# The gated delta rule on one core: values activated one iteration ahead, norm products and projections placed between the levels of the triangular inverse

### What is the reference?

```python
mixed = lax.conv_general_dilated(mixed, conv_w, ...)          # 4 taps, per channel
mixed = jax.nn.silu(mixed).transpose(0, 2, 1)
...
q = _l2norm(q); k = _l2norm(k)
def step(state, ts):
    q_t, k_t, v_t, g_t, b_t = ts
    state = state * g_t[..., None, None]
    kv_mem = jnp.einsum('bhk,bhkv->bhv', k_t, state)
    delta = b_t[..., None] * (v_t - kv_mem)
    state = state + jnp.einsum('bhk,bhv->bhkv', k_t, delta)
    o_t = jnp.einsum('bhk,bhkv->bhv', q_t, state)
    return (state, o_t)
_, core = lax.scan(step, state0, (qs, ks_, vs, ge, bs_))
core = core * lax.rsqrt(jnp.mean(core * core, axis=-1, keepdims=True) + EPS)
core = core * (1.0 + norm_w) * jax.nn.silu(z)
return jnp.einsum('bsv,hv->bsh', core, W_out)
```

### What was edited?

Four things move, and the amount of work stays the same. ScalarE applies silu to the two value groups (2 and 3) at the end of the turn before, ahead of the last two squarings, and VectorE's convolution steps 6 to 11 come earlier. On TensorE, the W products of the level 32 stand back to back, the key norms come before the X products of that level, projection job 6 comes between its two X products and job 7 between the two W products of the level 64. The query norms (TensorE and ScalarE) move from the end of the turn to the place before the X products of the level 64; on ScalarE job 7 is copied and group 1 activated before the last negation. The products of the level 16 wait for half as many copies as before. PSUM banks are dealt out anew for this, with `sqo_done` counting one turn ahead, and the transposes of the values wait for the squaring that last read their bank.

```diff
--- before.py
+++ after.py
...
         T_AT = [[3, 6], [7, 8]]
-        WB, XB = [0, 4], [2, 6]
+        WB, XB = [6, 4], [0, 2]
+        DB, OB = [6, 4, 0, 2], [1, 3, 5, 7]
         CSTEPS = CONV_T * PAD
...
         FB = ZB + YB
-        SB, QB = 5, [1, 3]
+        SB, QB = 3, [5, 7]
...
-                    pool.wait_ge(sqo_done, i * NG + g + 1)
+                    pool.wait_ge(sqo_done, (i + 1) * NG + g + 1)
                     if g:
...
+            act.sem_inc(sqo_done, NG)
             copy_projected(0, range(2 * CONV_T))
...
             row_exponents(0)
+            silu(0, 2)
+            silu(0, 3)
...
             def body(i, last):
-                silu(i, 2)
-                silu(i, 3)
-
                 act.wait_ge(n_done, i * NG + NG)
...
                     negate(2 + c, w32[:, half_units(c), :], units(c, 2 * BLK))
-                    if not last:
-                        copy_projected(i + 1, [6 + c])
-                for c in range(CH):
-                    negate(4 + c, w64[P // 2:, half_units(c), :], units(c, P // 2)[P // 2:])
                 if not last:
+                    copy_projected(i + 1, [6])
+                negate(4, w64[P // 2:, half_units(0), :], units(0, P // 2)[P // 2:])
+                if not last:
+                    copy_projected(i + 1, [7])
                     silu(i + 1, 1)
+                negate(5, w64[P // 2:, half_units(1), :], units(1, P // 2)[P // 2:])
+                if not last:
                     log_norms(i + 1)
                     exponents(i + 1, 0)
+                    query_norms(i + 1)
                 for v in range(VPK):
                     act.wait_ge(s1_mm, i * VPK + v + 1)
-                    act.copy(s1[:, v, :, :].rearrange("p b n -> p (b n)"), ps[:, 2 * v, :]).then_inc(s1_done, 1)
+                    act.copy(s1[:, v, :, :].rearrange("p b n -> p (b n)"), ps[:, DB[v], :]).then_inc(s1_done, 1)
...
                             act.wait_ge(h_done, (i + 1) * NG + g + 1)
-                            act.activation(sqo[:, g, :, :].rearrange("p b n -> p (b n)"), ps[:, 2 * g + 1, :],
+                            act.activation(sqo[:, g, :, :].rearrange("p b n -> p (b n)"), ps[:, OB[g], :],
                                            ACT.Square).then_inc(sqo_done, 1)
...
                     exponents(i + 1, 1)
-                    query_norms(i + 1)
                     row_exponents(i + 1)
+                    silu(i + 1, 2)
+                    silu(i + 1, 3)
                 square_outputs(1)
...
                 pe.wait_ge(sq_done, n * 2 + 2)
+                pe.wait_ge(proj_copied, n * 4 * CONV_T + 14)
                 for half in range(2):
...
                 for g, (v, c) in enumerate(GC):
+                    pe.wait_ge(sqo_done, i * NG + g + 1)
                     for b in range(B):
...
                         project_next(j)
-                    pe.wait_ge(proj_copied, (i + 1) * 4 * CONV_T + 2 * CONV_T)
+                    pe.wait_ge(proj_copied, (i + 1) * 4 * CONV_T + CONV_T)
                 else:
...
                 project_next(4)
+                if not last:
+                    pe.wait_ge(proj_copied, (i + 1) * 4 * CONV_T + 2 * CONV_T)
                 pe.wait_ge(ubd_in, i * 8 * NBLK + 8 * NBLK)
...
                     mm.then_inc(w_mm, 1)
-                    project_next(6 + c)
+                if not last:
+                    pe.wait_ge(proj_copied, (i + 1) * 4 * CONV_T + 3 * CONV_T)
+                    key_norms(i + 1)
                 for c in range(CH):
...
                     mm.then_inc(x_mm, 1)
-                if not last:
-                    pe.wait_ge(proj_copied, (i + 1) * 4 * CONV_T + 3 * CONV_T)
-                    key_norms(i + 1)
+                    if c == 0:
+                        project_next(6)
                 for c in range(CH):
...
                     mm.then_inc(w_mm, 1)
+                    if c == 0:
+                        project_next(7)
+                if not last:
+                    query_norms(i + 1)
                 for c in range(CH):
...
                     for b in range(B):
-                        mm = pe.matmul(ps[:, 2 * g, b * P:(b + 1) * P], u128[:, g * B + b, :], vtok[:, g, b, :],
+                        mm = pe.matmul(ps[:, DB[g], b * P:(b + 1) * P], u128[:, g * B + b, :], vtok[:, g, b, :],
                                          start=True, stop=True)
...
                     pe.wait_ge(proj_copied, (i + 1) * 4 * CONV_T + 4 * CONV_T)
+                    pe.wait_ge(lnk_done, i + 2)
                 for g in range(VPK):
...
                     for b in range(B):
-                        mm = pe.matmul(ps[:, 2 * g, b * P:(b + 1) * P], kw[:, g, b, :], dl[:, g, b, :],
+                        mm = pe.matmul(ps[:, DB[g], b * P:(b + 1) * P], kw[:, g, b, :], dl[:, g, b, :],
                                          start=True, stop=True)
...
                     for b in range(B):
-                        mm = pe.matmul(ps[:, 2 * g + 1, b * P:(b + 1) * P], dl[:, g, b, :], pr[:, g, b, :],
+                        mm = pe.matmul(ps[:, OB[g], b * P:(b + 1) * P], dl[:, g, b, :], pr[:, g, b, :],
                                          start=True, stop=True)
...
                     for b in range(B):
-                        mm = pe.matmul(ps[:, 2 * g, b * P:(b + 1) * P], k1[:, b, :], s1[:, v, b, :],
+                        mm = pe.matmul(ps[:, DB[g], b * P:(b + 1) * P], k1[:, b, :], s1[:, v, b, :],
                                          start=True, stop=True)
...
                     for b in range(B):
-                        mm = pe.matmul(ps[:, 2 * g, b * P:(b + 1) * P], u128[:, g * B + b, :], vtok[:, g, b, :],
+                        mm = pe.matmul(ps[:, DB[g], b * P:(b + 1) * P], u128[:, g * B + b, :], vtok[:, g, b, :],
                                          start=True, stop=True)
...
                 if not last:
-                    pe.wait_ge(sqo_done, i * NG + VPK)
-                    query_norms(i + 1)
-                    pe.wait_ge(lnk_done, i + 2)
+                    pe.wait_ge(lnq_done, (i + 1) * 2 + 2)
                 for v in range(VPK):
...
                     for b in range(B):
-                        pe.matmul(ps[:, 2 * g + 1, b * P:(b + 1) * P], dl[:, g, b, :], pr[:, g, b, :],
+                        pe.matmul(ps[:, OB[g], b * P:(b + 1) * P], dl[:, g, b, :], pr[:, g, b, :],
                                   start=True, stop=False)
-                        mm = pe.matmul(ps[:, 2 * g + 1, b * P:(b + 1) * P], s1[:, v, b, :], qg[:, v, b, :],
+                        mm = pe.matmul(ps[:, OB[g], b * P:(b + 1) * P], s1[:, v, b, :], qg[:, v, b, :],
                                          start=False, stop=True)
...
             pe.wait_ge(h_done, (NKH + 1) * NG)
-            pe.wait_ge(sqo_done, NKH * NG)
+            pe.wait_ge(sqo_done, (NKH + 1) * NG)
             output(NKH)
...
                     turn_block(c, 0, 32, 32, 0)
+                convolve_next(6, 7, 8)
                 for c in range(CH):
...
                     dve.wait_ge(dl_mm, i * NG + g + 1)
-                    dve.tensor_copy(dl[:, g, :, :].rearrange("p b n -> p (b n)"), ps[:, 2 * g, :]).then_inc(dl_done, 1)
+                    dve.tensor_copy(dl[:, g, :, :].rearrange("p b n -> p (b n)"), ps[:, DB[g], :]).then_inc(dl_done, 1)
...
                     dve.scalar_tensor_tensor(
-                        h[:, g, :, :], banked(2 * g + 1), normw[:, v:v + 1],
+                        h[:, g, :, :], banked(OB[g]), normw[:, v:v + 1],
                         by_batch(sz[:, v, :])[:, :, c * P:(c + 1) * P], ALU.mult, ALU.mult).then_inc(h_done, 1)
...
-                convolve_next(6, 7)
+                convolve_next(9, 10)
                 dve.wait_ge(normw_picked, i + 1)
...
                     for b in range(B):
-                        dve.scalar_tensor_tensor(vtok[:, g, b, :], ps[:, 2 * g, b * P:(b + 1) * P],
+                        dve.scalar_tensor_tensor(vtok[:, g, b, :], ps[:, DB[g], b * P:(b + 1) * P],
                                                  negc[:, b, v:v + 1], vtok[:, g, b, :], ALU.mult, ALU.add
                                                  ).then_inc(r_done, 1)
-                convolve_next(8)
                 for v in range(VPK):
...
                     dve.wait_ge(dl_mm, i * NG + g + 1)
-                    dve.tensor_copy(dl[:, g, :, :].rearrange("p b n -> p (b n)"), ps[:, 2 * g, :]).then_inc(dl_done, 1)
-                convolve_next(9, 10)
+                    dve.tensor_copy(dl[:, g, :, :].rearrange("p b n -> p (b n)"), ps[:, DB[g], :]).then_inc(dl_done, 1)
+                convolve_next(11)
                 scale_output(2)
                 scale_output(3)
-                convolve_next(11)
```

### What does the profiler show before the change?

The page is one execution under the profiler, slowest core; times in us unless marked ns, Lnnn a source line. Parts: engine busy times, 40 slices in busy tenths (PEclk is TensorE's granted clock), DMA queues, the critical chain, the costliest instruction groups (busy, mean ns, idle before and its releaser), DMA issues. The chain is left out here.

```text
span 1872.2 us, 32460 instructions
## 1 busy us (share of the span) xinstructions
PE 1613.1 (86%) x11226; PEld 1229.2 (66%) x11226; DVE 1154.6 (62%) x2648; ACT 842.9 (45%) x1882; POOL 393.9 (21%) x326
## 2 busy tenths in 40 slices
PE   6799999999999999999999998777578989888863
PEld 3576776776876876876776767746457757755542
DVE  4767877778778678778778677532233323366674
ACT  3554554554554554545645644121115534635531
POOL 3312322312313223223213212170010110021000
PEclk8789989889889889889889899788779999988886
DMA  2112102112112112112012021000300000020001
GB/s 89 46 18 62 45 16 62 39 22 62 39 22 62 39 22 62 39 22 62 24 37 58 9 56 23 1 34 12 145 1 1 0 0 0 0 82 1 1 1 70
DMA packets 125035, 65.03 MB, mean 35 GB/s; under 512 B 107168, under 2 KB 112416, under 8 KB 122176
## 3 DMA queue, kind: packets, MB, share of 16 engines
q1 hardware_dynamic: 89888, 61.33, 11.1%
q10 hardware_dynamic: 35104, 3.15, 1.4%
HBM read 56.98 MB, written 7.47 MB: 34 GB/s over the span
## 5 line engine op out<-in xcount | busy, mean ns | idle before, releaser
L903 DVE SCALAR_TENSOR_TENSOR d_act_t<-d_raw,d_taps,d_act_t 128x1024 f32<-128x1024 f32 x192 | 255.6, 1339 | 5.8 <-ACT d_act_t L496 2.4
L629 PE MATMUL d_ps<-x_feat,d_w 128*128 128x512 f32 x512 | 243.1, 614 | 1.0 <-DVE d_g_rows L877 1.0
L629 PEld LDWEIGHTS d_ps<-x_feat,d_w 128*128 128x128 f32 x512 | 93.7, 192 | 99.5 <-issue 95.0
L436 POOL TENSOR_TENSOR d_raw<-d_act_t 128x1024 f32<-128x1024 f32 x32 | 62.5, 1954 | 437.9 <-ACT d_act_t L501 437.9
L468 POOL TENSOR_TENSOR d_sqsum<-d_sqsum,d_sqo 128x512 f32<-128x512 f32 x64 | 89.6, 1401 | 268.8 <-ACT d_sqo L604 266.2
L493 ACT COPY d_raw<-d_ps 128x512 f32<-128x512 f32 x128 | 75.2, 588 | 132.6 <-PE d_ps L629 130.6
L673 PE MATMUL d_ps<-d_wo,d_dl 128*128 128x256 f32 x544 | 120.3, 379 | 1.6 <-ACT d_sqo L604 1.6
L561 ACT ACTIVATE d_sz<-d_ps 128x512 f32<-128x512 f32 x64 | 40.0, 625 | 178.5 <-PE d_ps L629 178.5
L629 PE MATMUL d_ps<-x_feat,d_wz 128*128 128x512 f32 x256 | 119.0, 598 | 0.0
L673 PEld LDWEIGHTS d_ps<-d_wo,d_dl 128*128 128x128 f32 x544 | 103.3, 190 | 22.6 <-issue 8.9
L430 POOL TENSOR_TENSOR d_e<-d_gb,d_future 128x512 f32<-128x512 f32 x64 | 82.4, 1318 | 163.1 <-DMA d_gb<-d_rows 149.4
(11 more groups left out here) (294 smaller groups left out, 3624.1 us busy)
## 6 DMA issues: line engine op xcount, KB each, us to landing
d_gb<-d_rows SPq DMA_DIRECT2D x16, 1024.0 KB, 5.3
d_w<-in_w SPq DMA_DIRECT2D x16, 512.0 KB, 3.4
d_wo<-in_wout SPq DMA_DIRECT2D x17, 256.0 KB, 2.8
d_wz<-in_wz SPq DMA_DIRECT2D x16, 256.0 KB, 2.8
d_blocks_u<-d_inv SPq DMA_DIRECT2D x16, 256.0 KB, 2.0
d_nblk<-d_blocks_n SPq DMA_DIRECT2D x16, 128.0 KB, 2.0
d_u<-d_blocks_u SPq DMA_DIRECT2D x128, 16.0 KB, 2.4
m_wqn<-in_m_wqn SPq DMA_DIRECT2D x1, 2048.0 KB, 9.6
```

The lines of the kernel that those rows point to most:

```text
L629: last = pe.matmul(out, weights[:, k, f * P:(f + 1) * P], x.feat[:, k, half * 512:(half + 1) * 512], start=k == 0, stop=k == KT - 1)
L903: dve.scalar_tensor_tensor(acc, raw[:, f, :, k:k + S], taps[:, f * TAPS + k:f * TAPS + k + 1], acc, ALU.mult, ALU.add).then_inc(conv_step, 1)
```

### How long did it take before?

| | before |
|---|---|
| median of the timed runs | 1879.38 us |
| profiled execution, own time | 1873.99 us |
| its span | 1872.2 us, granted TensorE clock 0.88 of full |
| busy over the span | TensorE 86%, VectorE 62%, ScalarE 45%, GpSimd 21% |
| loop over the heads | about 71.7 us a turn (the same instruction, line 493, starts at 599.94 and at 671.62 us) |
| in one turn (566 to 637.4 us) | TensorE busy 66.92 us, VectorE 53.41 us, ScalarE 36.66 us |
| one half projection | L629, four instructions, 1.98 us in the timeline |
| copy of one half out of PSUM | L493 and L496, 588 and 694 ns |

### What was expected?

The heads' loop was taken as bound by TensorE in program order. Per turn, 3.5 + 3.5 - 5.5 = 1.5 us gained, less 3 to 5 for half clock: 2 to 3 us longer, about 35 us over 15 turns; 1914 us, range 1868 to 1948.

### Did it help?

Run time went up by 4.3%.

| | before | after |
|---|---|---|
| median | 1874.66 us (4 runs, 1869.67 to 1880.53) | 1954.0 us (4 runs, 1951.5 to 1961.65) |
| ratio | | 1.0429, 95% interval 1.0379 to 1.0478 |
| span, granted clock | 1872.2 us, 0.88 | 1949.6 us, 0.86 |
| one turn of the loop, mean of 15 | 71.92 us | 77.03 us |
| TensorE without work in those 15 turns | 70.8 us | 102.1 us |

The change made the kernel 79 us slower. A turn is counted from one transpose of the keys to the next: line 685 before, started first at 60.5 and last at 1139.3 us, and line 691 after, at 59.5 and 1214.9 us. Those 15 turns hold 76.6 of the 77.4 us between the spans, and what lies outside them differs by 0.8 us.

A forecast was written before the change was run, and what follows sets the result against it.

The forecast's parts named there:

- silu one turn ahead wins: At the turn's start, value transposes no longer wait 2.57 us or run slow: about 4 us, 3.5 counted as real.
- VectorE's inversion: Blocks' inversion, starting after the pr products, becomes the path to the level 16; so 3.5 of about 4 us count.
- the second W product of the level 32 must wait 2.2 us for VectorE: With job 6 gone from between, it waits for VectorE's second set of transposes, some 2.2 us after the first W product.
- the query norms must wait 3.3 us for copy, silu and square after job 7: Before the level 64's X products: chain ends 4.2 us after job 7, W product covers 1, some 3.3 us idle.
- the half clock comes back under job 6 and the query norms: Two new waits beside small products should bring half clock under these products (1.9 us each, doubled), at 3 to 5 us.
- the old stretch of half clock would be given back: The half-clock stretch of 8 us and more gives back about 3.5 us a turn if it vanished.
- the two terms of the clock: Per turn: new half clock under job 6 and query norms costs 3 to 5 us; the old stretch gives back 3.5.

### Why the direction was right and the size wrong

The main cause of the 79 us: the change took projection job 6 out from between two W products of the level 32 and put the query norms right behind a chain that starts with job 7, so TensorE waits twice in every turn, and each wait brings a stretch at half clock. With products that nobody needs put into both waits the kernel took 1857.7 us instead of 1954.0. The time that TensorE spends in these places, idle or on useless products, stayed the same, so these 96 us, more than the whole loss, were half clock. With the projections and key norms of the levels put back in their old order, and nothing else, it took 1791.3 us, faster than before the change by 4.5%; that order alone is worth 163 us. In the traces of these two, TensorE's time without work falls by 73 us over the 15 turns, and the time that the same work takes by 83 us.

- That silu one turn ahead wins: right. I put the gain at 3.5 us a turn; with this part alone the turn fell by 3.4 us, from 71.92 to 68.56 us, and the kernel took 1814.0 us. Within the changed kernel the stretch from the key products to the level 16 became 4.8 us shorter. I had held VectorE's inversion to be the next limit there; it was not.
- That the second W product of the level 32 must wait 2.2 us for VectorE: right but for 0.2 us, 1.96 us in the trace.
- That the query norms must wait 3.3 us for copy, silu and square after job 7: right, up to 3.2 us, 45.3 us in 15 turns. Both waits together are 5.0 us a turn, forecast 5.5.
- That the half clock comes back under job 6 and the query norms, at 3 to 5 us a turn: right in place, wrong in size, and this is the step that failed. The half clock took in far more than those two products: often the key norms (up to 3.57 us for 1.95) and the X products of the level 32 (1.06 for 0.69), in seven turns all of the X products of the level 64 (3.67 for 2.07), and in three turns the W products of the level 64 (1.97 for 1.14, twice) and job 7 (3.78 for 1.98). In the 15 turns TensorE was at half clock for some 277 us, 18.5 us a turn. Filling the waits alone made the same work 5.7 us a turn shorter, and did not take all of the half clock away.
- That the old stretch of half clock would be given back, 3.5 us a turn "if it vanished": too large. Where it was tried without the new waits (silu ahead, the order of the levels as before, the query norms in their new place), moving the norms took a turn from 68.56 to 66.65 us, 1.9 us. In the changed kernel the X products of the level 64 were still at half clock in seven turns.
- The sum: the two terms of the clock came to 3 to 5 less 3.5 us, about 0.5 us a turn longer. From the kernel with silu ahead alone to the changed kernel, the same work took 3.9 us a turn longer (994.4 to 1053.3 us in 15 turns), and the time without work grew by 4.5 us a turn (33.9 to 102.1). So 2 to 3 us a turn and 35 us in all were forecast, 5.1 us a turn and 79 us came: the clock came 3.4 us a turn over its forecast, the idle time 1.0 us under it. The median lies 6 us above the range.

The Trainium skill, "TensorE: Matmul & The Clock Gate", section "HAM oscillation — how this bites in real kernels", tells of a kernel in which each wait for data brings the clock down, so that every tile after it starts cold, and it counts the loss as half of the throttled time. By that rule the 191 us of half-clock time that the fillings took away are worth an estimated 96 us, which the rounding of the clock makes good to about 11 us. The traces agree within that: the same work took 85 us less in them. The medians, 1954.0 and 1857.7, are 96.3 us apart.

What stays open: why the clock falls in some turns and not in others behind the same row of products. With only the first wait filled, job 6 ran in 1.98 us in eight turns of 15 and in 3.2 to 3.8 us in the other seven, although TensorE waited before it in none of them and had only small products there. Open too is how much of the fall is idle time and how much the small products: each filling takes away idle time and adds a large product at once.

### What carries over to other kernels?

Before a product is moved in the list of the busiest engine, look at what it had been covering: here a 1.98 us projection filled the time that VectorE needed between two small products. Something that ends a chain over three engines belongs at least that chain's length (here 4.2 us) behind its start, with work between. And price a new wait of TensorE at more than its length: two waits of 2.0 and 3.2 us cost twice over, once as idle time (5.0 us a turn) and about as much again as half clock in the products behind them (5.7 us).

### What did the runs show that was not expected?

Added work can make a kernel faster: 120 more instructions on TensorE, all of them useless, took 96 us off. As a probe this tells the cost of the clock from the cost of the wait, since the instructions behind can't start earlier: added work and idle time left made 101.4 us over 15 turns, where 102.1 us had been idle.

Idle times of 2.0 and 3.2 us were enough to bring half clock when small products stood around or behind them, while before the change a wait of 1.47 us ahead of the level 16, behind large projections, left the clock full. And no wait is needed: before the change the clock fell from full to half at the level 64 although TensorE had worked for 11.95 of the 12.00 us before.

The loop before the change was periodic: from 311 us on job 4 started every 71.7 us, with the half clock in the same place each time. After it, turns differ: the starts of job 4 at 177.29, 250.85, 325.90, 402.57 and 480.79 us are 73.6, 75.1, 76.7 and 78.2 us apart, with the same instructions in each. The same page of the Trainium skill says in "Part 1: The HAM clock gate" that the phase of the hardware's watching runs free of the kernel, so that the cold stretch varies from run to run; here it varies from turn to turn. That the phase is the reason is not shown by any run here. Whole runs vary too: with the query norms alone put back, one run took 1842.8 us at a granted clock of 0.905 and another 1868.6 us at 0.895.
